# High half of the p=4 states copied by ScalarE, small steps of the norms on GpSimd, reordered tail

## What was changed

`FAST` becomes empty, so the p=4 chains have R on ScalarE, as the other lengths have. For groups 0 to 2 the steps `variance + eps` and `-mean` of both norms go from VectorE to POOL. In group 3 the score products are split in two (`SD`, `SC`) with the log product (`LG`) ahead of them, `V` comes after them, the filler products before `AB` are 18 and not 14, the node sums are split by half of the edges (`OE`, `O`), and the last chunk's norm is made by VectorE for batches 0, 1 and by ScalarE for 2, 3, with a DMA each. The order texts of all engines are new.

```diff
-FAST = (4,)
+FAST = ()
 PE_ORDER = """
...
-    L430@4035 OX0@6 GM0@1720 NP1@4 GM1 NP0@3 OX1@5 OX2@4 GM2 GX3 GX2 GX0 GX1 Q1@3 Q0@0 V1@2 V0@1 SC@7 OX3@3 AB0@0
-    AB1@2 MW0@1 MW1@7 O2 O0 O1 O3
+    L430@0725 OX0@4 GM0@1367 NP1@0 GM1 NP0@2 OX1@0 GM2 OX2@5 GX2 GX1 GX0 GX3 OX3@26 Q0@3 Q1@1 LG@7 SD SC V0@3 V1@1
+    AB1@3 AB0@7 MW0@1 MW1@3 OE1 OE0 O1 O0 OE2 O2 OE3 O3
 """
 ACT_ORDER = """
...
-    XH2 HP1 HP0 GX2 GX0 Q1 Q0 V1 V0 SC MW0 MW1 F2 F0 F1
+    HP0 GX2 GX0 Q0 Q1 V0 V1 SC MW0 MW1 F1 F0 F3
 """
 DVE_ORDER = """
...
-    C430 S431 N2 S430 ST2 N3 ST1 ST3 3: H1 H0 H3 H2 C100 S100 C101 D100 C102 S101 S102 2: GS 3: D101 C200 D102 2:
...
-    C411 D400 2: VT2 3: S411 R411 2: O3 3: D411 C410 2: VT3 3: N0 R410 S410 C421 D410 ST0 C420 R421 S421 N1 D421 ST1
-    R420 S420 D420 N2 ST2 C431 C430 S431 NP1 S430 TP1 NP0 TP0 AP1 AP0 LP1 LP0 GX3 GX1 Q1 Q0 SCA SCB AB0 AB1 MW0 MW1
-    VT2 VT0 VT1 VT3 F3
+    2: O1 3: D401 2: VT1 3: S400
+    2: O2 3: C411 D400 2: VT2 O3 3: S411 2: VT3 3: D411 C410 S410 N0 C421 D410 ST0 S421 C420 N1 D421 ST1 S420 N2
+    D420 ST2 C431 C430 S431 NP1 TP1 S430 NP0 TP0 AP1 AP0 LP1 LP0 GX1 GX3 Q0 Q1 SCA SCB AB1 AB0 MW0 MW1 VT1 VT0 VT2
+    VT3 F2 F3
 """
...
-WARM_LAST = 14
+WARM_LAST = 18
...
@@ gpsimd
+                    r, to = rstd[:, k, :], shift[:, int(kind == "RT"), k, :]
+                    if i < ITERS - 1:
+                        pool.tensor_tensor(r, mv[:, :, k, 1], eps_c[:, 0:1].broadcast_to([128, G]), ALU.add)\
+                            .then_inc(S["variance"], 1)
+                        pool.wait_ge(S["variance"], N["variance"][kind, at, i])
                     pool.tensor_tensor(r, r, half_c[:, 0:1].broadcast_to([128, G]), ALU.pow).then_inc(S[done], 1)
...
+                    if i < ITERS - 1:
+                        pool.tensor_tensor(to, mv[:, :, k, 0], minus_c[:, 0:1].broadcast_to([128, G]), ALU.mult)\
+                            .then_inc(S["negated" + last[-1]], 1)
+                        pool.wait_ge(S["negated" + last[-1]], N[last][at, i])
                     pool.wait_ge(S[done], N[done][at, i])
-                    to = shift[:, int(kind == "RT"), k, :]
                     pool.tensor_tensor(to, to, r, ALU.mult).then_inc(S[last], 1)
@@ vector
                 for b in range(G):
                     ins = dve.bn_aggr(mv[:, b, k, :], stats[:, b, k, :])
+                if i < last:
+                    ins.then_inc(S[done], 1)
+                    return
                 link(ins)
-                TS(shift[:, n, k, :], mv[:, :, k, 0], -1.0, None, ALU.mult)
+                if ("F" if n else "A", str(k), i) in ACTS:
+                    TS(shift[:, n, k, :], mv[:, :, k, 0], -1.0, None, ALU.mult)
                 TS(rstd[:, k, :], mv[:, :, k, 1], EPS, None, ALU.add).then_inc(S[done], 1)
...
-                for b in range(G):
+                for b in range(2 if k == 3 else G):
@@ tensor
+            def scores_of(to, k, start, stop):
+
+                for b in (2 * k, 2 * k + 1):
+                    ins = mm(to[0:16, 0:E], a_blk[:, b, :], qe[:, k, (b % 2) * E:(b % 2 + 1) * E],
+                             start=(start and b == 2 * k), stop=(stop and b == 2 * k + 1))
+                return ins
+
+            def to_nodes(job, ec, start, stop):
+
+                c = int(job[1])
+                for to, cols in out_parts(c) if job[2] == last else [(bank(job), slice(0, G * D))]:
+                    for hl in (HI, LO):
+                        ins = mm(to, sel_s[:, ec, c * 128:(c + 1) * 128], mw[:, hl, ec, cols],
+                                 start=(start and hl == HI), stop=(stop and hl == LO))
+                return ins
...
                 elif kind == "SC":
                     if i == last:
-                        pe.wait_ge(S["log_done"], 1)
-                        mm(bank(job)[0:16, 0:E], ident[0:16, 0:16], log_b[:, :], start=True, stop=False)
+                        pe.wait_ge(S["lrelu_ready"], N["lrelu_ready"]["1", i])
+                        scores_of(bank(("LG", "", i)), 1, False, True).then_inc(S["sc_full"], 1)
+                        continue
...
+                elif kind == "LG":
+                    pe.wait_ge(S["log_done"], 1)
+                    mm(bank(job)[0:16, 0:E], ident[0:16, 0:16], log_b[:, :], start=True, stop=False)
+                elif kind == "SD":
+                    pe.wait_ge(S["lrelu_ready"], N["lrelu_ready"]["0", i])
+                    scores_of(bank(("LG", "", i)), 0, False, False)
...
+                elif kind == "OE":
+                    pe.wait_ge(S["mw_ready"], N["mw_ready"]["0", i])
+                    to_nodes(job, 0, False, False)
                 elif kind == "O":
-                    c = int(at)
+                    if i == last:
+                        pe.wait_ge(S["mw_ready"], N["mw_ready"]["1", i])
+                        to_nodes(job, 1, False, True).then_inc(S["out_full"], 1)
+                        continue
```

More of the change, by code:

```diff
@@ L93 @@
-    L300@760 2: V1@5 3: L311@1347 L310@2604 2: AB0@1 AB1@3 3: L321@7526 2: MW0@0 MW1@4 3: L320@1357 2: O0@2 3:
-    L401@604 L400@315 2: O2@7 O3@2 O1@6 3: L411@4031 L410@5674 L421@0315 N0@6 L420@2740 N1@3 L431@5617 N2@2
-    L430@4035 OX0@6 GM0@1720 NP1@4 GM1 NP0@3 OX1@5 OX2@4 GM2 GX3 GX2 GX0 GX1 Q1@3 Q0@0 V1@2 V0@1 SC@7 OX3@3 AB0@0
-    AB1@2 MW0@1 MW1@7 O2 O0 O1 O3
+    U0@0 W@12 U1@3 Z0@4 U2@5 Y0@6 Z1@7 Z2@0 U3@1 Y1@2 H0@3 1: U0@4 0: Y2@5 Z3@7 H1@6 1: U1@0 0: Y3@1 H2@2 H3@7 1:
+    Z0@6 Z1@5 0: P@4 L101@301 L100@275 L102@301 L103@274 1: U2@5 Y1@3 Y0@0 0: L200@174 L201@623 E@71 1: Z2@5 0:
@@ new lines @@
+    L210@2036 L211@4203 1: U3@1 0: L301@762 L300@405 1: Z3@3 0: LN@7 2: U1@6 1: Y3@1 0: L311@2405 L310@3712
+    L321@4056 2: Z1@3 0: L320@1724 2: U3@5 0: L401@603 1: Y2@7 0: L400@214 N0@0 2: U0@6 0: N1@3 L411@1452 N2@0
+    L410@3145 2: Z0@6 0: L421@0213 2: U2@4 0: L420@5271 L431@3062 L430@5710 1: H1@3 0: N3@6 2: Y1@2 1: H3@5 H0@4 2:
+    Z3@7 Y0@1 1: H2@0 3: U1@6 1: L102@325 L101@471 L100@063 2: Z2@2 0: GX3@5 GX1@4 GX0@7 GX2@1 1: L103@063 2: Y3@7
+    3: U0@0 1: L200@164 2: Y2@2 0: Q0@7 Q1@5 1: L201@604 0: V1@1 3: Z1@3 Z0@7 0: SC@6 1: L210@5023 L211@4165 0:
@@ new lines @@
+    AB0@2 3: U2@3 0: AB1@7 V0@0 3: U3@4 1: L301@165 0: MW1@7 1: L300@032 0: MW0@4 1: L311@6157 0: O1@3 1: L310@0421
+    0: O3@6 1: L321@5730 0: O2@4 1: L320@2165 0: O0@7 1: L400@304 L401@126 N1@5 L410@7034 N2@1 L411@5260 L420@7341
+    L421@2560 N0@7 L430@4312 L431@6504 2: H2@7 1: N3@1 2: H3@3 H0@2 H1@5 3: Y0@6 Y1@0 2: L100@471 L102@325 L103@467
+    L101@103 3: Z2@2 2: L200@561 1: GX3@0 GX2@3 2: L201@475 1: GX1@6 GX0@1 3: Z3@7 2: L210@4156 L211@0154 1: Q0@6
+    Q1@2 2: L301@013 1: SC@5 V0@4 2: L300@621 1: V1@0 3: Y2@3 Y3@7 2: L311@4256 L310@1265 1: AB1@4 AB0@0 MW0@1 MW1@2
@@ new lines @@
+    2: L321@6540 1: O0@7 2: L320@2165 1: O1@3 O2@4 2: L401@071 L400@265 1: O3@3 2: L411@0714 L410@5627 N0@3
+    L421@1046 N1@5 L420@2310 L431@7465 N2@2 L430@3104 3: H3@7 2: N3@6 3: H1@5 H2@2 H0@1 L100@034 L101@675 L102@210
+    L200@346 L103@721 2: GX1@5 GX0@0 GX2@4 GX3@6 3: L201@327 L210@1273 L211@2417 2: V0@3 Q1@5 Q0@4 3: L301@026 2:
+    V1@1 3: L300@735 2: SC@0 3: L311@2647 L310@3516 2: AB0@2 AB1@0 3: L321@4513 2: MW1@6 MW0@7 3: L320@2504 2: O0@1
+    3: L401@367 L400@250 2: O3@4 O1@1 O2@6 3: L411@7352 L410@0136 L421@7524 N0@1 L420@6307 N1@2 L431@5146 N2@3
@@ L127 @@
-    TC401 TC400 2: F0 3: i411 g411 f411 o411 TC411 2: F1 3: i410 g410 f410 o410 2: F2 3: i421 g421 o421 TC410 f421
-    2: F3 3: g420 i420 f420 TC421 o420 A0 TC420 i431 g431 f431 XH0 o431 A1 g430 i430 XH1 f430 TC431 A2 o430 TC430
-    XH2 HP1 HP0 GX2 GX0 Q1 Q0 V1 V0 SC MW0 MW1 F2 F0 F1
+    X0 CA0 CA1 CA2 CA3 X1 W U0 X2 U1 X3 Z0 U2 1: X0 0: Y0 Z1 LW Z2 U3 1: X1 0: H0 Y1 1: U0 X2 0: H1 Z3 Y2 1: X3 U1
+    0: Y3 H2 H3 1: Z1 0: i101 g101 o101 i100 g100 o100 i102 TC101 g102 TC100 o102 TC102 g103 o103 R102 R100 R101 1:
@@ new lines @@
+    Z0 U2 2: X0 0: i103 1: Y1 Y0 0: TC103 g200 i200 R103 g201 TC200 o201 i201 o200 TC201 R200 R201 i210 g210 f210
+    o210 TC210 g211 i211 f211 R210 1: Z2 0: o211 TC211 R211 1: U3 2: X1 0: i301 g301 o301 i300 TC301 g300 o300 R301
+    1: Z3 0: LN TC300 1: Y3 0: R300 i311 g311 f311 2: U1 0: o311 2: X3 0: TC311 R311 i310 f310 g310 o310 i321 TC310
+    f321 R310 o321 g321 2: Z1 0: g320 TC321 f320 i320 o320 R321 TC320 R320 g401 i401 o401 2: U3 0: TC401 g400 o400
+    i400 1: Y2 0: TC400 R401 R400 2: U0 X2 0: i411 g411 f411 A0 TC411 o411 g410 i410 f410 R411 o410 A1 g421 TC410
@@ new lines @@
+    f421 o421 i421 R410 2: Z0 0: A2 TC421 3: X1 0: R421 g420 i420 f420 o420 3: X0 0: TC420 g431 i431 R420 f431 2: U2
+    0: o431 i430 g430 f430 TC431 o430 TC430 1: H1 2: Y1 1: H3 0: A3 1: H0 2: Z3 Y0 1: H2 3: U1 1: i102 g102 o102
+    i101 TC102 g101 o101 i100 g100 o100 R102 TC100 0: GX1 GX0 GX2 1: i103 g103 R100 2: Z2 1: TC103 TC101 2: Y3 0:
+    GX3 1: R101 3: X2 X3 U0 1: g200 o200 i200 o103 0: Q0 Q1 1: TC200 R103 i201 g201 2: Y2 1: R200 TC201 3: Z1 1:
```

(143 more changed lines are left out.)

82 lines of the change are left out of this document (7 added, 75 removed).

## What the kernel has to compute

```python
# x: (16, 512, 128); adj: (512, 512)
def L0(x):                                    # graph convolution twice, then LSTMs over windows
    h = relu(adj @ (x @ Wg0 + bg0))
    h = relu(adj @ (h @ Wg1 + bg1))
    for p in 1, 2, 3, 4:                      # window of p tokens, an LSTM with its own weights
        last = lstm_last(p, windows of p tokens of h)      # steps t = 0 .. p-1
        h[:, last token of each window] = last
    return h
def L1(h):                                    # graph attention over 256 edges, 4 heads
    Xq, Xv = h @ W_lin.T, h @ W_val.T
    e = einsum(leaky_relu(Xq[src] + Xq[dst], 0.2), a) + log(adj[src, dst] + 1e-8)
    attn = softmax of e over the edges of one src
    return segment_sum(attn * Xv[dst], src) @ W_out.T
x = layernorm(x + L0(x))
out = layernorm(x + L1(x))
```

## Where the time went without the edit

| | before |
|---|---|
| time, median of 3 | 484.51 us (482.5 to 485.33) |
| profiled execution, own time | 482.21 us |
| its span | 480.4 us |
| PE busy | 450.4 us (94%) |
| PE weight load busy | 385.8 us (80%) |
| DVE busy | 379.1 us (79%) |
| ACT busy | 356.4 us (74%) |
| POOL busy | 95.1 us (20%) |

### Profiler output for the unedited kernel

How to read it: one execution, slowest core, us unless ns; L and a number is a source line. 1 busy time by engine, 2 the same in 40 slices (tenths; PEclk the granted TensorE clock), 3 DMA queues, 4 the chain that set the end, 5 groups by cost and what they waited for, 6 DMA issues and landing times.

```text
span 480.4 us, 7616 instructions
## 1 busy us (share of the span) xinstructions
PE 450.4 (94%) x2520; PEld 385.8 (80%) x2520; DVE 379.1 (79%) x972; ACT 356.4 (74%) x732; POOL 95.1 (20%) x111
## 2 busy tenths in 40 slices
PE   8999999999999999999999999899989989888952
PEld 7878788899988878999988779889867779877541
DVE  2575798578976888798985999999948888998555
ACT  5373977876667896889778989588779886886403
POOL 3260025011314111022034000031430000326003
PEclk9999999999999999999999999999999999999978
DMA  7800000300012200004013000023140000140002
GB/s 224 297 33 34 3 30 16 111 22 24 24 44 67 65 3 1 1 23 132 23 49 110 18 1 1 1 66 111 46 132 1 1 1 1 49 127 2 0 0 87
DMA packets 29530, 23.77 MB, mean 49 GB/s; under 512 B 2562, under 2 KB 25604, under 8 KB 29236
## 3 DMA queue, kind: packets, MB, share of 16 engines
q1 hardware_dynamic: 28340, 20.15, 13.3%
q0 software_dynamic: 1152, 3.15, 2.2%
HBM read 15.95 MB, written 7.34 MB: 48 GB/s over the span
## 4 chain that ended last, share of the span: by engine, by line
PE 58%; DVE 22%; ACT 10%; issue 5%; POOL 2%; DMA 2%; POOLq 0%; SPq 0%; DVEq 0%; ACTq 0%
PE ps L1053 11%; PE ps L1055 10%; PE ps L1054 10%; PE ps L1109 5%; PE ps L1106 5%; PE ps L1105 5%; ACT gates L592 4%; DVE stats L867 2%; PE ps L1200 2%; PE ps L1282 2%; PE ps L1264 2%; DMA x_in<-x 2%; PE ps L1137 1%; PE ps L1298 1%; ACT res L600 1%
## 5 line engine op out<-in xcount | busy, mean ns | idle before, releaser
L592 ACT ACTIVATE gates<-ps,lbias 128x256 f32<-128x256 f32 (+3 forms) x312 | 160.5, 568 | 22.5 <-PE ps L1109 17.2
L1053 PE MATMUL ps<-h_t,wl_s 128*128 128x256 f32 (+3 forms) x240 | 81.3, 339 | 2.2 <-DVE h_t L928 1.4
L545 POOL TENSOR_TENSOR rstd<-rstd,half_c 128x4 f32<-128x4 f32 x31 | 33.5, 1079 | 247.3 <-DVE rstd L873 247.3
L1054 PE MATMUL ps<-h_t,wl_s 128*128 128x256 f32 (+3 forms) x240 | 78.7, 328 | 0.0
L1055 PE MATMUL ps<-h_t,wl_s 128*128 128x256 f32 (+3 forms) x240 | 78.7, 328 | 0.0
L670 ACT ACTIVATE gates<-cell 128x512 f32<-128x512 f32 (+2 forms) x88 | 45.6, 521 | 21.4 <-DVE cell L821 18.3
L1105 PE MATMUL ps<-rec,wl_s 128*128 128x256 f32 (+3 forms) x192 | 58.6, 312 | 2.3 <-DVE rec L838 1.2
L1106 PE MATMUL ps<-rec,wl_s 128*128 128x256 f32 (+3 forms) x192 | 58.3, 310 | 0.0
L1109 PE MATMUL ps<-rec,wl_s 128*128 128x256 f32 (+3 forms) x192 | 52.8, 315 | 3.9 <-DVE rec L859 3.8
L1053 PEld LDWEIGHTS ps<-h_t,wl_s 128*128 128x128 f32 x240 | 45.2, 189 | 8.1 <-DVE h_t L928 1.9
L600 ACT ACTIVATE res<-res,shift,rstd 128x128 f32<-128x128 f32 x108 | 44.4, 485 | 5.6 <-POOL shift L550 5.4
(11 more groups left out here) (192 smaller groups left out, 1025.4 us busy)
## 6 DMA issues: line engine op xcount, KB each, us to landing
x_in<-x SPq DMA_DIRECT2D x16, 256.0 KB, 3.4
res<-x SPq DMA_DIRECT2D x16, 256.0 KB, 3.0
out<-res SPq DMA_DIRECT2D x16, 256.0 KB, 2.5
rows_d<-res SPq DMA_DIRECT2D x12, 256.0 KB, 2.6
res<-adjT SPq DMA_DIRECT2D x4, 256.0 KB, 5.7
gates<-w_ih SPq DMA_DIRECT2D x1, 1024.0 KB, 7.3
gates<-w_hh SPq DMA_DIRECT2D x1, 1024.0 KB, 9.7
res<-consts SPq DMA_DIRECT2D x1, 449.0 KB, 7.2
```

The lines of the kernel that those rows point to most:

```text
L545: pool.tensor_tensor(r, r, half_c[:, 0:1].broadcast_to([128, G]), ALU.pow).then_inc(S[done], 1)
L592: act.activation(gates[:, s, g, 0:w], gate_bank(p, t, k, i, g)[:, 0:w], ACT.Tanh if g == GG else ACT.Sigmoid, bias=lbias[:, 0, p - 1, g:g ...
L1053: mm(o, l[HI], r[HI], start=start, stop=False)
L1054: mm(o, l[HI], r[LO], start=False, stop=False)
```

## Forecast, written ahead of the run

The matrix engine was taken to bound the body except in LSTM stretches with ScalarE and VectorE nearly full, the tail one serial chain; 0.5 + 1.7 + 1.5 + 0.6 + 0.3 = 4.6 us off 484.5 gave 479.9 us, range 475.5 to 485.

## On the chip

Slower: a run takes 0.93% more time than it did.

The changed kernel takes 489.12 us (median of 5, 487.92 to 489.22) against 484.8 us before (median of 5): ratio 1.0093, 95% interval [1.0063, 1.0123]. It is slower by about 4.5 us. The profiled execution has a span of 487.2 us, against 480.4 us.

A forecast was written before the change was run, and what follows sets the result against it.

The forecast's parts named there:

- ScalarE takes back what VectorE's shorter queue gives; the body gains 0.5 us, uncertain by 2.: Body, LSTM stretches: 24 copies of 0.42 us leave VectorE, full ScalarE takes most back; 0.5 us gain, 2 either way.
- The way to the other side: Body: copies queue behind gates and norms on ScalarE, 18 steps 0.4 us later, 7 us, about 487 us; slower 0.13.
- The value products behind the scores: 1.7 us.: Tail: value products behind the scores, log product ahead of the wait, 2.4 us together; leaky ReLU wait leaves 1.7 us.
- The clock should hold, 1.5 us.: Tail: values and 18 fillers inside the softmax cut idle time, clock holds for later products; 1.5 us at 7 in 10.
- the tail's forecast gain of 4.1 us: Tail: 1.7 us from value products, 1.5 from the clock, 0.6 from halved output sums, 0.3 from the last norm.
- Node sums in halves 0.6 us, the last norm on two engines 0.3 us.: Tail: half of each output sum runs before the last weights, 0.6 us; two engines share the last norm, 0.3 us.
- The norms' small steps: nothing.: Body: the norms' small steps lengthen a chain on idle POOL, off the path; no effect on the time.

## Review

### Why the prediction was wrong

The forecast was 4.6 us of gain, to 479.9 us; the kernel became about 4.5 us slower, 489.1 us. **The main cause: the copy of the p=4 high halves by ScalarE, together with the job orders written around it, makes the body longer.** (The high half is the part of a new LSTM state for which the next step's products wait first; the body is all that runs ahead of group 3's attention, the tail.) In the profiles the body became 6.8 us longer and the tail kept its 34.7 us. Neither part pays alone, as tried. The copy put into the old kernel by itself made it 18.5 us slower (502.98 us). The changed kernel with the high halves back on VectorE took 493.6 us, 4.5 us more than with the copy. The new waits of TensorE in the body, 2.11 us for the attention of group 2 and 1.39 us at 228 us, came with the new orders: they are there without the copy too.

The split of the 4.5 us between copy and orders stays open. By subtraction the rest of the change won back 14 of the copy's 18.5 us: 2.6 us by where two new constants put the tiles behind them, none by the norms' small steps, none, net, by the tail, and some 11 us by the new orders. This takes the parts as independent, and they are not; the 18.5 us also hold for one placement of the copies, where 11 of 24 stood behind a norm, against 4 in the changed kernel.

- *"ScalarE takes back what VectorE's shorter queue gives; the body gains 0.5 us, uncertain by 2."* This step failed first, in sign and in size: the body became 6.8 us longer in the profile. It weighed busy time on the two engines and took the handover as small, and it put the new orders at nothing. But each p=4 step is a chain, and a copy on ScalarE can stand in line behind norms of 1.65 us and another chain's gates: with the copy alone TensorE waited 12.9 us for such copies, up to 2.9 us at a time, although VectorE had 7 us less to do. The 18.5 us are 0.8 us for each of the 24 copies. The new orders avoid these waits and bring others.
- *The way to the other side (each step 0.4 us later for its copy, 18 steps, about 487 us)*, held to be the less likely case, came near the time by another mechanism. It is what the copy alone did, at about twice the price a copy. In the changed kernel TensorE waits 1.6 us in all for ScalarE's copies; before, it waited 2.3 us for high halves of either engine. The loss stands in other waits (2.2 us more idle time in the body); some 1.2 us of the profiles' 6.8 us is in neither the idle time nor the clock, and is not accounted for. The two stretches of 3.41 us at half clock are up to 3.4 of the 6.8 us of the profiles, but little of the 4.5 us of the medians, as the mean granted clock of the two kernels is nearly the same over their executions (0.982 and 0.981). Nor do the dips and the waits ahead of them set the time by themselves: with the two jobs moved that stood ahead of them, both dips vanished and the time stayed at 489.4 us, as new waits and a new dip took their place.
- *"The value products behind the scores: 1.7 us."* The scores came 1.2 us earlier, but the exponential came 0.8 us later. The step missed what else stands in ScalarE's order: the copies of the values, and behind them the table load for Exp of 1.28 us, which before ran during the scores. The Trainium skill says in "ScalarE: Activation LUTs", section "What ACT_TABLE_LOAD costs", that a load takes about 1283 ns; the trace agrees with 1.28 us. The Trainium skill adds a drain of about 1380 ns there, and here none is seen: the exponential starts 0.01 us after the load.
- *"The clock should hold, 1.5 us."* It did not, as TensorE still waited 2.6 us for the attention (2.9 us before). That belongs to the same missed load. With the table loaded early that wait was 1.2 us, the clock held, and the tail was 3.4 us shorter in the profile; the median was 486.3 us, though four of ten executions took 488.0 us or more. So one load shut off most of the tail's forecast gain of 4.1 us.
- *"Node sums in halves 0.6 us, the last norm on two engines 0.3 us."* The first statistics start 0.5 us sooner behind the last low half of the weighted edge values (0.8 us against 1.3 us), and the rest from there to the end is 0.4 us shorter (11.1 against 11.5 us). Both fit; neither was tried alone.
- *"The norms' small steps: nothing."* Right within the noise: alone they gave a ratio of 1.0009 [0.9981, 1.0038].

The changed kernel also gains 2.6 us by an accident, since its two new constants shift the tiles behind them. The orders without the copy were tried only with that shift and with the new tail, and with each high half behind the fp32 state, where before 11 of 24 stood ahead of it. So their own price isn't known apart from these.

### What to carry to other kernels

In a chain of short steps price an engine move by the queue in which the moved piece will stand (here a norm of 1.65 us), and not by the balance of busy times. When work moves behind a softmax's scores, look at what else the activation engine has to do before its exponential, the table load included; an Exp on a tiny tile during a wait takes it away. Taking away single waits may give nothing: here both clock dips went and the time stayed (489.4 us), as other waits came, so measure the whole. And before two profiles are compared, look at whether each is a typical execution: here the one before was 2.6 us faster than its median, with a clock that held better.

### What the runs showed of the hardware

- **Where a tile lies changes the spacing of products.** Two constants of 4 bytes a partition, allocated ahead of the operands, changed the median start-to-start time of products of 256 columns from 114 to 120 ns and of 512 columns from 232 to 227 ns, at full clock, over the whole trace; with the constants behind all tiles both are back, at 114 and 232 ns. The Trainium skill's "TensorE: Matmul & The Clock Gate", section "Back-to-back issue gap", has N / 2.4 + 2.5 ns for the isolated gap of a product of N columns, which gives 109 and 216 ns as an estimate; all measured spacings are above it by 5 to 16 ns, and differ with the place. In the same section the Trainium skill has about 131 ns a product sustained at 512 columns; these products (fp32r, a weight load each) take 227 to 232 ns. Why one width gains and the other loses was not tried.
- **The clock falls behind waits, but not behind each.** In the changed kernel waits of TensorE of 1.39 us (with 0.50 us just before) and 1.68 us were each followed by 3.41 us at half clock. One of 1.47 us before the change was not, and with the copy undone one of 1.67 us was not. One of about 2.1 us, for the same attention product, was followed by a dip in one kernel and by none in another. At half clock products of 256 columns start 0.21 us apart and not 0.12 us, so a dip of 3.41 us costs about 1.5 us, an estimate, and at most 1.7 us.
- **The mean clock differs from one execution to the next of the same kernel.** It was 0.971 to 0.988 over 26 executions of the kernel before, with times from 482.3 to 488.0 us.
